# A decoder layer on one core: another order of the software pipeline on all engines, and the large weights on ScalarE's DMA queue

**Trace summary.** The page is one execution under the profiler, slowest core; times in us unless marked ns, Lnnn a source line. Parts: engine busy times, 40 slices in busy tenths (PEclk is TensorE's granted clock), DMA queues, the critical chain, the costliest instruction groups (busy, mean ns, idle before and its releaser), DMA issues.

```text
span 956.2 us, 44877 instructions
## 1 busy us (share of the span) xinstructions
PE 913.8 (96%) x18386; PEld 813.5 (85%) x18386; DVE 845.5 (88%) x1291; ACT 646.3 (68%) x1350; POOL 808.1 (85%) x1032
## 2 busy tenths in 40 slices
PE   5699999999999999999999999999999999999885
PEld 3587988988898899889989998998898899889763
DVE  4679999999999999999999999999999999999752
ACT  2155676777677677767777777677677767767763
POOL 1467888889998989999889999988998999888855
PEclk9799999999999999999999999999999999999996
DMA  4643454343344433334444333444433345443100
GB/s 128 145 103 94 116 121 113 95 101 90 95 120 117 119 96 92 95 90 115 118 118 101 96 95 88 109 118 118 111 95 95 88 100 121 115 113 96 44 12 15
DMA packets 81810, 95.83 MB, mean 100 GB/s; under 512 B 14560, under 2 KB 64864, under 8 KB 81760
## 3 DMA queue, kind: packets, MB, share of 16 engines
q1 hardware_dynamic: 81760, 95.12, 40.9%
HBM read 15.37 MB, written 4.19 MB: 20 GB/s over the span
## 4 chain that ended last, share of the span: by engine, by line
PE 90%; ACT 3%; POOL 2%; issue 1%; SPq 1%; DMA 1%; DVE 1%; POOLq 0%; ACTq 0%; DVEq 0%
PE bank L450 12%; PE slot L475 11%; PE slot L443 7%; PE slot L458 6%; PE slot L434 6%; PE slot L405 6%; PE slot L407 6%; PE slot L406 6%; PE slot L468 5%; PE slot L413 3%; PE slot L414 3%; PE slot L415 3%; PE slot L422 2%; PE bank L580 1%; PE bank L501 1%
## 5 line engine op out<-in xcount | busy, mean ns | idle before, releaser
L405 PE MATMUL slot<-xnT_split,w_hi 128*128 128x256 f32 x512 | 156.7, 306 | 7.6 <-POOL xnT_split L1152 5.0
L407 PE MATMUL slot<-xnT_split,w_lo 128*128 128x256 f32 x512 | 146.0, 285 | 0.0
L406 PE MATMUL slot<-xnT_split,w_hi 128*128 128x256 f32 x512 | 145.7, 285 | 0.0
L450 PE MATMUL bank<-wo,oT 128*128 128x128 f32 x1024 | 124.7, 275 | 2.4 <-ACT oT L865 1.6
L450 PEld LDWEIGHTS bank<-wo,oT 128*128 128x128 f32 x1024 | 121.9, 192 | 5.6 <-issue 2.9
L405 PEld LDWEIGHTS slot<-xnT_split,w_hi 128*128 128x128 f32 x512 | 98.7, 193 | 8.6 <-ACT v L802 3.1
L406 PEld LDWEIGHTS slot<-xnT_split,w_hi 128*128 128x128 f32 x512 | 99.3, 194 | 0.1
L407 PEld LDWEIGHTS slot<-xnT_split,w_lo 128*128 128x128 f32 x512 | 98.0, 191 | 0.0
L443 PEld LDWEIGHTS slot<-pT,v 64*64 64x64 f32 x4096 | 67.1, 134 | 26.6 <-issue 26.6
L881 DVE TENSOR_TENSOR q_cos<-slot,rope_c 128x1024 f32<-128x1024 f32 x64 | 77.4, 1210 | 2.5 <-PE slot L407 1.9
L881 DVE TENSOR_TENSOR q_sin<-slot,rope_s 128x1024 f32<-128x1024 f32 x64 | 77.7, 1214 | 2.1 <-issue 1.4
(11 more groups left out here) (169 smaller groups left out, 2858.7 us busy)
## 6 DMA issues: line engine op xcount, KB each, us to landing
q_swap<-q_sin SPq DMA_DIRECT2D x256, 128.0 KB, 2.3
k_swap<-k_sin SPq DMA_DIRECT2D x256, 128.0 KB, 2.3
xv<-xnT_split SPq DMA_DIRECT2D x64, 128.0 KB, 2.3
x_in<-in_x SPq DMA_DIRECT2D x64, 64.0 KB, 1.8
x_res<-in_x SPq DMA_DIRECT2D x64, 64.0 KB, 1.8
ctxT<-in_ctx_t SPq DMA_DIRECT2D x64, 64.0 KB, 1.9
out_y<-y SPq DMA_DIRECT2D x64, 64.0 KB, 1.6
probs<-in_w_q SPq DMA_DIRECT2D x1, 512.0 KB, 3.5
```

The costliest lines, as they stand in the source:

```text
L405: mm(cols, hi, xnT_hi, start=True, stop=False)
L406: mm(cols, hi, xnT_lo, start=False, stop=False)
L407: last = mm(cols, lo, xnT_hi, start=False, stop=True)
L450: last = mm(psum[:, 0:D], oT[t.par][:, pair, :], wo[:, pair, :], start=pair == 0, stop=pair == PAIRS - 1)
```

**Old kernel.**

| | before |
|---|---|
| time, median of 3 runs | 957.11 us (954.3 to 962.16) |
| the profiled execution, its own time | 958.12 us |
| its span in the trace | 956.2 us |
| mean granted TensorE clock | 0.981 |

**Reference program.**

```python
# x, ctx: (128, 64, 128)
h = layernorm(x)                                   # no scale, no shift
q, k, v = split(h @ W_qkv)                         # 16 heads of 64
q, k = rotary(q), rotary(k)
p = softmax(where(causal, q @ k.T / 8, -1e9))
x = x + (p @ v) @ W_out
h = layernorm(x)                                   # cross attention, 16 heads of 8
cq, ck, cv = h @ Wq.T + bq, ctx @ Wk.T + bk, ctx @ Wv.T + bv
x = x + (softmax(cq @ ck.T / sqrt(8)) @ cv) @ Wo.T + bo
y = (layernorm(x) @ sign(W).T) * scale + bias      # sign: +1 where W >= 0, else -1
out = x + clip(y, -100, 100)
```

**Change tried.** Every engine's list of operations in a trip is put in another order, tiles are counted by other stages in places (`b0` for `b1` where the operation moved across the end of a trip), the PSUM rings follow the new order, and the waits that the new order implies are left out as before. In the setup the three large weights are issued from ScalarE's queue in place of SyncE's, and TensorE centres `w_q` ahead of turning the rope tables and `w_k` behind the first two transposes.

The diff, cut to its core (the lists of the other engines are reordered in the same manner):

```diff
-    LAST_STAGE = 6
+    LAST_STAGE = 7
...
-        V_A, Q0, SCORES_A, Q1, SCORES_B = range(5)
-        in_slot0 = [(2, 0, a_v), (1, 1, d_q0sin), (2, 0, d_sub), (1, 1, d_q1), (2, 1, d_sub)]
-        ATTEND_A, C_ATTEND_A, PROBS_T_B, ATTEND_B, V_B, C_ATTEND_B, PROBS_T_A = range(7)
-        in_slot1 = [(3, 0, a_oT), (4, 0, a_coT), (3, 1, a_pT), (3, 1, a_oT), (2, 1, a_v), (4, 1, a_coT),
-                    (2, 0, a_pT)]
-        C_SCORES_B, C_PROBS_T_A, K0, C_SCORES_A, C_PROBS_T_B, K1 = range(6)
-        in_slot2 = [(4, 1, d_csub), (4, 0, a_cpT), (1, 1, d_k0), (3, 0, d_csub), (4, 1, a_cpT), (1, 1, d_k1sin)]
+        SCORES_B, C_PROBS_T_A, V_A, C_ATTEND_A, SCORES_A, V_B, C_PROBS_T_B = range(7)
+        in_slot0 = [(3, 1, d_sub), (4, 0, a_cpT), (2, 0, a_v), (4, 0, a_coT), (2, 0, d_sub), (2, 1, a_v),
+                    (4, 1, a_cpT)]
+        ATTEND_A, Q0, PROBS_T_B, ATTEND_B, Q1, PROBS_T_A = range(6)
+        in_slot1 = [(3, 0, a_oT), (1, 1, d_q0), (3, 1, a_pT), (3, 1, a_oT), (1, 1, d_q1), (2, 0, a_pT)]
+        C_ATTEND_B, C_SCORES_B, K0, C_SCORES_A, K1 = range(5)
+        in_slot2 = [(5, 1, a_coT), (4, 1, d_csub), (1, 1, d_k0), (3, 0, d_csub), (1, 1, d_k1)]
...
         def _(sp):
             sp.dma_start(ident[:], ident_in).then_inc(ident_loaded, 16)
-            sp.dma_start(w_raw[0], w_q).then_inc(w_in[0], 16)
...
-            sp.dma_start(w_raw[1], w_k).then_inc(w_in[1], 16)
...
-            sp.dma_start(w_raw[2], w_v_in).then_inc(w_in[2], 16)
...
-            run(sp, step, 6)
+            run(sp, step, 7)
...
+                if b1.exists():
+                    pe.wait_ge(*read_out(in_bank0, X_T_B, s))
...
+                    transpose(x_psum_b[:, 0:P], xn[0][b1.par][:], ident[:]).then_inc(t_xT, 1)
+                    if not b1.exists(2):
+                        centred(SPLIT_ORDER[1])
...
+            pe.wait_ge(centre_ready, 1)
+            centred(SPLIT_ORDER[0])
             pe.wait_ge(rope_loaded, 4 * 16)
             for table in range(2):
                 last = transpose(SPLIT_SLOT[2][:, table * SEQ:(table + 1) * SEQ],
                                  rope_raw[:, table, :, :].rearrange("p a d -> p (a d)"), ident[0:SEQ, 0:SEQ])
             last.then_inc(rope_turned, 1)
-            pe.wait_ge(centre_ready, 1)
-            for of in SPLIT_ORDER[0:2]:
-                centred(of)
-            run(pe, step, 6)
+            run(pe, step, 5)
...
+            act.dma_start(w_raw[0], w_q).then_inc(w_in[0], 16)
+            act.dma_start(w_raw[1], w_k).then_inc(w_in[1], 16)
+            act.dma_start(w_raw[2], w_v_in).then_inc(w_in[2], 16)
+            run(act, step, 5)
...
-            run(dve, step, 6)
+            run(dve, step, 5)
```

More of the change, by code:

```diff
@@ L321, in step @@
             def step(s):
-                a0, b0, a2, b2, a3, b3 = (s.tile(*at) for at in ((0, 0), (0, 1), (2, 0), (2, 1), (3, 0), (3, 1),))
-                a6, b6 = (s.tile(*at) for at in ((6, 0), (6, 1),))
+                a0, b0, a2, b2, a3, b4 = (s.tile(*at) for at in ((0, 0), (0, 1), (2, 0), (2, 1), (3, 0), (4, 1),))
+                a6, b7 = (s.tile(*at) for at in ((6, 0), (7, 1),))
+                if b4.exists():
+                    if not b4.looped:
+                        if b4.exists(2):
+                            sp.wait_ge(d_x1, b4.n - 1)
+                    sp.sem_inc(s_to_res)
+                    sp.dma_start(x_res[b4.par][:], x[bass.ds(b4.n * P, P), :]).then_inc(res_loaded[b4.par], 16)
@@ new lines, in step @@
+                if a3.exists():
+                    if not a3.looped:
+                        if a3.exists(2):
+                            sp.wait_ge(t_ck, a3.n - 1)
+                    if a3.exists(2):
+                        sp.wait_ge(t_cv, a3.n - 1)
+                    sp.sem_inc(s_to_ctx)
+                    sp.dma_start(ctxT[a3.par][:], ctx_t[:, bass.ds(a3.n * P, P)]).then_inc(ctx_loaded[a3.par], 16)
+                if a2.exists():
+                    if not a2.looped:
+                        sp.wait_ge(g_xlo, a2.n + 1)
+                        if a2.exists(2):
+                            sp.wait_ge(t_v, a2.n - 1)
+                    sp.sem_inc(s_to_xv)
+                    sp.dma_start(xv[a2.par][:].bitcast(F32), xnT_split[:, :, own(a2)].bitcast(F32)).then_inc(x_moved[a2.par], 16)
@@ new lines, in step @@
+                if b2.exists():
+                    if not b2.looped:
+                        sp.wait_ge(g_xlo, b2.n + 1)
+                    if b2.exists(2):
+                        sp.wait_ge(t_v, b2.n - 1)
+                    sp.sem_inc(s_to_xv)
+                    sp.dma_start(xv[b2.par][:].bitcast(F32), xnT_split[:, :, own(b2)].bitcast(F32)).then_inc(x_moved[b2.par], 16)
+                if b2.exists():
+                    if not b2.looped:
+                        sp.wait_ge(d_q0sin, b2.n + 1)
+                    sp.sem_inc(s_to_q0)
+                    swap(q_swap[0], q_sin[0], q0_swapped)
@@ new lines, in step @@
+                if b3.exists():
+                    if not b3.looped:
+                        pe.wait_ge(*read_out(in_slot0, SCORES_B, s))
+                    if not b3.exists(2):
+                        pe.wait_ge(act_setup, 1)
+                    pe.sem_inc(t_to_s)
+                    masks(scores_psum_b)
+                    scores(scores_psum_b, b3).then_inc(t_s, 1)
+                if b5.exists():
+                    pe.wait_ge(*read_out(in_slot2, C_ATTEND_B, s))
+                    if not b5.looped:
+                        pe.wait_ge(a_cpT, b5.n + 1)
+                    pe.sem_inc(t_to_co)
+                    cross_attend(c_attend_psum_b, b5).then_inc(t_co, 1)
@@ L492, in step @@
+                if b4.exists():
+                    pe.wait_ge(*read_out(in_bank1, C_Q_B, s))
+                    if not b4.exists(2):
+                        pe.wait_ge(rest_split, 1)
+                    pe.wait_ge(a_x1T, b4.n + 1)
+                    mm(c_q_psum_b[:, 0:P], cwq[:], x1nT[b4.par][:], start=True, stop=True).then_inc(t_cq, 1)
                 if a3.exists():
@@ L500, in step @@
                         pe.wait_ge(a_coT, b5.n + 1)
                     mm(c_out_psum_b[:, 0:D], coT[b5.par][:], cwo[:], start=True, stop=True).then_inc(t_cout, 1)
+                if a3.exists():
+                    if not a3.looped:
+                        pe.wait_ge(*read_out(in_bank1, OUT_A, s))
+                    if not a3.exists(2):
+                        pe.wait_ge(rest_in, ALL_REST)
+                    pe.wait_ge(a_oT, a3.n + 1)
+                    out_proj(out_psum_a, a3).then_inc(t_out, 1)
@@ new lines, in step @@
+                if a5.exists():
+                    pe.wait_ge(*read_out(in_bank0, X2_T_A, s))
+                    transpose(x2_psum_a[:, 0:P], xn[2][a5.par][:], ident[:]).then_inc(t_x2T, 1)
+                if a4.exists():
+                    if not a4.looped:
+                        pe.wait_ge(*read_out(in_slot0, C_PROBS_T_A, s))
+                    pe.wait_ge(g_cprobs, a4.n + 1)
+                    transposes(c_probs_t_psum_a, cprobs[a4.par]).then_inc(t_cpT, 1)
+                if a5.exists():
+                    pe.wait_ge(*read_out(in_bank1, FFN_A, s))
+                    if not a5.exists(2):
+                        pe.wait_ge(rest_split, 1)
+                    pe.wait_ge(a_x2T, a5.n + 1)
+                    mm(ffn_psum_a[:, 0:D], x2nT[a5.par][:], fw[:], start=True, stop=True).then_inc(t_ffn, 1)
@@ new lines, in step @@
+                if b1.exists():
+                    if not b1.looped:
+                        pe.wait_ge(*read_out(in_slot1, Q0, s))
+                    if not b1.exists(2):
+                        pe.wait_ge(w_split, SPLIT_Q)
+                    if not b1.looped:
+                        pe.wait_ge(a_xT, b1.n + 1)
+                    pe.wait_ge(g_xlo, b1.n + 1)
+                    projection_t(q0_psum, 0, 0).then_inc(t_q0, 2)
+                if a3.exists():
+                    if not a3.looped:
+                        pe.wait_ge(*read_out(in_bank0, C_K_A, s))
+                    if not a3.exists(2):
+                        pe.wait_ge(rest_in, ALL_REST)
+                    pe.wait_ge(ctx_loaded[a3.par], a3.landed)
+                    mm(c_k_psum_a[:, 0:P], cwk[:], ctxT[a3.par][:], start=True, stop=True).then_inc(t_ck, 1)
@@ L552, in step @@
+                if b3.exists():
+                    pe.wait_ge(*read_out(in_slot1, PROBS_T_B, s))
+                    pe.wait_ge(g_probs, b3.n + 1)
+                    transposes(probs_t_psum_b, probs[b3.par]).then_inc(t_pT, 1)
+                if a3.exists():
+                    pe.wait_ge(*read_out(in_bank0, C_V_A, s))
                     if not a3.exists(2):
                         pe.wait_ge(rest_in, ALL_REST)
-                    pe.wait_ge(ctx_loaded[a3.par], a3.landed)
-                    mm(c_k_psum_a[:, 0:P], cwk[:], ctxT[a3.par][:], start=True, stop=True).then_inc(t_ck, 1)
+                    mm(c_v_psum_a[:, 0:D], ctxT[a3.par][:], cwv[:].rearrange("p a c -> p (a c)"),
```

(113 more changed lines are left out.)

781 lines of the change are left out of this document (312 added, 469 removed).

**Predicted.** The prediction took TensorE to bound the kernel where the change acts. From 957.1 us it took 4.5 us (loop) and 4 us (setup) and added 2 us (late arrivals): 950.6 us, predicted as 950.5 us, range 938 to 964.

**Effect.** The edit hardly moved the run time (+0.29%).

The new order takes 960.24 us (median, 957.13 to 964.54, 20 runs) against 956.9 us of the kernel before in the same runs: ratio 1.0029, 95% interval 1.0016 to 1.0043. It is 0.3% slower, a small difference, but the interval does not reach 1. The profiled execution took 961.43 us, its span is 959.6 us.

The account below looks back on a forecast made before the run.

Parts of the forecast that it names:

- Fill and drain: Trips written out in front of and behind the loop: called a rotation of the same work, counted as 0 us.
- The small-tile matmuls form four groups in both orders: TensorE's stream: the small-tile matmuls form four groups before and after, so no gain or loss was counted.
- fewer changes between fp32 and fp32r: Loop, TensorE: V_A into K0 and V_B into Q1 save 2 x 0.07 us a pair, about 4.5 us over 32 pairs.
- an earlier start and a shorter chain: Setup: centring w_q on landing gains 2.5 us, Q0 behind the second centring without its split 1.5 us; 4 us.
- Late arrivals: Between attend and out_proj: less cover, oT's copy with some 0.1 us to spare; 0.06 us a pair, 2 us lost.
- The rival I named for the slow side: ScalarE's chain late by 0.3 us at two places per pair, costing 19 us, ending at 970 us; slower by over 1%: 0.17.

**Why the prediction was wrong.**

The forecast was 950.5 us: 4.5 us gained in the loop, 4 us in the setup, 2 us lost to late arrivals, nothing for fill (the trips written out in front of the loop) and drain (those behind it). The kernel took 960.24 us against 956.9 us. The main cause is that in these trips, which run once and whose code is fetched while it runs, TensorE runs out of instructions among its small matmuls (scores, attend, cross scores, cross attend), and that the new order pays more for this: 7.1 us of gaps of up to 1.4 us against 0.5 us before, each ending 2.3 to 2.8 us after the start of a packet of instructions on the DMA queue; from the loop's second pass to its last there is neither packet nor gap. Writing out six more trips of TensorE alone cost the new order 8.4 us in these trips (971.03 us in all) and the old order 3.7 us (959.3 us). With scores and attend of five such trips left out and replaced by two wide matmuls each, only 1.6 us of these gaps were left, and the last three trips took 81.91 us in place of 86.68 us, near the 80.96 us of before. The time of that run fell by only about 1 us, within the intervals: by my estimate from the starts the wide matmuls were 3.8 us longer than what they replaced, and two groups that ran where the granted clock was 0.66 took 1.4 us longer. The new order has its small matmuls in longer runs (up to 148 in place of 132, and 132 and 80 with only two others between them). That this is why it pays more fits, but was not tested by itself, nor was where the runs fall against the blocks in which the code is fetched. A second loss, 3.3 us at the very end, has another cause, which stays open.

The Trainium skill, "Runtime: NRT & Kernel Launch", section "Instruction fetch mechanics", says that the sequencer fetches instructions in blocks of 16 KiB (256 instructions) while it runs, and that this is hidden because issuing is slower than fetching. The block size agrees with this trace (0.52 MB in 32 packets). That it is hidden does not hold here: in these runs 60 small matmuls with their weight loads start within 0.9 us, and the gaps are up to 2.0 us long. The measurement decides.

**Fill and drain, "a rotation of the same work; I count nothing for them".** This is the step that failed. The last three trips took 5.7 us more and the stretch behind them 3.3 us more, 9 us together. Of the 5.7 us, 5.55 us are gaps of the instruction supply. A rotation of the same work is not the same program where code is fetched as it runs. The 3.3 us at the very end are not explained: with the last tile's operations moved forward on ScalarE and VectorE, and then on TensorE too, the stretch behind the last out-projection stayed at 33.9 and 33.1 us (33.4 before those edits, 29.9 in the old order), and in the last of these the granted clock (0.70 over this stretch) was no lower than in the old order (0.69).

**"The small-tile matmuls form four groups in both orders, so I count nothing there."** Wrong as well. There are four groups, but what they cost is not the same in both orders, neither in the loop nor in straight-line code. The loop's gain sits here: with attend right behind them, one of the two scores takes 0.93 us to the next start where it took 1.03 us; one of the two attends takes 1.03 us where it took 1.09 us; one cross attend takes 0.79 us where it took 0.90 us (the other, with the same neighbours in the old order, took 0.79 us in both, so this part is not explained); and both cross scores take 1.02 us where they took 1.04 us. That is 0.31 us a trip. The operations at the borders of these runs took some of it back (C_Q_B, the two matmuls between two of them, takes 0.42 us in place of 0.22), and 0.13 us was left.

**The loop, 4.5 us from fewer changes between fp32 and fp32r.** The size was near by luck, 27.59 us a trip against 27.72, 3.0 us in 23 trips. The reason was wrong. With the projections put apart again by one small fp32 operation each, V_A, K0 and that operation took 3.22 us and not more than the 3.23 us together: a small fp32 transpose in front of an fp32r matmul holds TensorE for 0.03 us in place of 0.11, which pays for the 0.20 us in place of 0.12 of the first fp32r one. I had read one half of a border, the late second start, and not the early first one in the same rows.

**The setup, 4 us from an earlier start and a shorter chain.** Too much by the time the loop runs. The first projection did start 3.5 us earlier (12.41 us, where it was 15.90 us). But the out-projection of pair 5 came only 2.55 us earlier in the two profiles, and those of the experiments scatter: 193.2 to 196.3 us in six with the new order (that with the lightened trips aside; mean 194.6), 195.2 and 196.3 us in two with the old. The mean gain is near 1 us, with 1.5 us of the new order's gaps already in it (0.5 us before). TensorE did start earlier (first wait 4.9 us in place of 6.74 us), but the wait moved on: for the low part of `w_v` TensorE waited 4.4 us, where it had waited 2.6 us, and the granted clock was 0.66 from 20 to 30 us (0.83 before). The queue has no part in it: with the loads back on SyncE the ratio to the kernel before was 1.0034 (1.002 to 1.0049), with them on ScalarE 1.0029 (1.0016 to 1.0043).

**Late arrivals, 2 us for a copy of oT with some 0.1 us to spare.** None in the loop: TensorE was busy for all of the 200 us from 300 to 500 us, and the copy ended 0.2 us ahead of its out-projection there (0.6 us before). The rival I named for the slow side, ScalarE late by 0.3 us twice a trip, did not occur; the slow side came by another way.

**What to carry to other kernels.**

Look at the instruction rows of the DMA part by window before counting prologue and epilogue as the same work: where they are not zero, code is fetched as it runs, and TensorE can run out of instructions among tiny matmuls there. To see whether a gap is of this kind, compare its end with the packets of instructions just ahead of it. An order that gains in the steady state can lose more than that in the straight-line trips, so price them on their own. Whether wide matmuls between the runs would help is not shown here. And read a border between two kinds of work from the last start before it to the second start behind it: one spacing alone can show a cost that its neighbour gives back.

**What the runs showed of the hardware.**

- Straight-line code of small matmuls outruns its supply: gaps of 0.3 to 2.0 us among them that no semaphore explains, up to two in a trip of some 1,150 matmuls and weight loads, each ending 2.2 to 3.1 us after a 16 KB packet of instructions starts (the unexplained 0.5 to 0.7 us at the very end aside, and two short ones of the old order, 0.2 and 0.3 us long, that end 3.3 and 3.9 us after one). In the loop behind its first pass there is none, and from 200 to 400 us no instruction packet.
- The first fp32r matmul behind a small fp32 one starts its successor 0.08 us late, and the fp32 one ahead of it is followed 0.08 us sooner; the sum is zero.
- 64 scores matmuls (64x64) take 0.93 us to the next start in front of 64 attend matmuls of the same shape, and 1.03 us in front of another kind.
- A gap of 1.61 us was followed by 5 us with a granted clock of 0.66, one of 1.99 us by 5 us at 1.00.
